# A Flamingo-like block on one core: time ramp as an addition, expert-major router logits, a new static order

### What is the reference?

```python
x = x + tanh(g_xattn[0]) * wkv(w, u, k=layernorm(x), v=ctx)      # recurrence over time
x = x + tanh(g_ffn[0])   * sign_ffn(layernorm(x), up, down, ...) # 256 -> 1024 -> 256, weights by sign
x = x + tanh(g_xattn[1]) * attention(layernorm(x), ctx, ...)     # keys: cached ctx and new
x = x + tanh(g_ffn[1])   * moe(layernorm(x), ...)

def wkv(...):            # step over t
    no = max(o, u + k_t); A = exp(o - no); E = exp(u + k_t - no)
    y = (A * p + E * v_t) / (A * q + E)
    no2 = max(w + o, k_t); A2 = exp(w + o - no2); E2 = exp(k_t - no2)
    p, q, o = A2 * p + E2 * v_t, A2 * q + E2, no2

def moe(x):              # shared expert and 7 routed ones, each 256 -> 256 -> 256
    out = expert(x, Ws1, Wsg, Ws2)          # silu(x @ w1) * (x @ wg) @ w2
    probs = softmax(x @ gate_w + gate_b)
    top 3 of probs + biases; their probs divided by their sum are the weights w_e
    return out + sum_e expert(x, W1[e], Wg[e], W2[e]) * w_e
```

### What does the change do?

1. The ramp. Before, TensorE added it while it turned the normalised rows: each of four transposes was followed by a matmul of a two-row operand (the split negative w by position) into the same place. Now a tile `ramp` (128 x 256, the position times max(w, 0)) is made once, and one addition of 128 x 512 puts it on the normalised rows before they are turned: on VectorE for group 0, on GpSimd for the other groups.
2. The logits. Before, twelve matmuls with the tokens as the stationary operand and eight columns of router weights moving gave them token-major. Now six matmuls with the router weights stationary and 256 tokens moving give them expert-major (8 x 256), ScalarE copies them to SBUF (into the tile of the rank comparisons), and two transposes turn them.
3. The table of ticks is new throughout: group 0 was placed first and the rest in the gaps.

```diff
-        w_raw = sb("w_raw", [2, D])
-        w_top = sb("w_top", [2, D], F32R)
-        w_row = sb("w_row", [2, D], F32R)
-        t_raw = sb("t_raw", [2, T])
-        t_row = sb("t_row", [2, T], F32R)
-        minus_row = sb("minus_row", [2, 1])
+        ramp = sb("ramp", [P, D])
+        time_col = sb("time_col", [P, 1])
+        logits_t = cmp[0:NE].rearrange("p a b c d -> p (a b c d)")
...
-                    sp.dma_start(w_raw[:], w_in.rearrange("(a d) -> a d", a=1).to_broadcast([2, D])).then_inc(s["ld_wrow"], 16)
+                    sp.dma_start(ramp[:], everywhere(w_in, D)).then_inc(s["ld_wrow"], 16)
...
                 for g in due("ktr", tick):
-                    pe.wait_ge(s["norm0"], g + 1)
-                    if g == 0:
-                        pe.wait_ge(s["wrow_ready"], 1)
+                    pe.wait_ge(s["ramped0"], 1)
+                    wait(pe, "ramped", g)
                     wait(pe, "xmh_ready", g - 1)
                     wait(pe, "xml_ready", g - 1)
-                    for c in range(C):
-                        for b in range(G):
-                            part = ktr_bank(g)[:, (c * G + b) * P:(c * G + b + 1) * P]
-                            nc.tensor.transpose(part, xwn[:, b, c * P:(c + 1) * P], ident[:])
-                            last = nc.tensor.matmul(part, w_row[:, c * P:(c + 1) * P], t_row[:], start=False, stop=True,
-                                                    skip_group_check=True)
-                    last.then_inc(s["ktr"], 1)
+                    transpose4(ktr_bank(g), xwn).then_inc(s["ktr"], 1)
...
-                    accumulate([(bank_out[:, b * NE:(b + 1) * NE], m[:, c, b * P:(b + 1) * P], w[:, c])
-                                for m, w in ((xmh, gate_hi), (xmh, gate_lo), (xml, gate_hi))
-                                for b in range(G) for c in range(C)], 0, 1).then_inc(s["logits"], 1)
+                    accumulate([(bank_out[0:NE, 0:N], w[:, c], m[:, c])
+                                for m, w in ((xmh, gate_hi), (xmh, gate_lo), (xml, gate_hi)) for c in range(C)], 0, 1).then_inc(s["logits"], 1)
+                for g in due("turn", tick):
+                    pe.wait_ge(s["logits_out"], g + 1)
+                    for b in range(G):
+                        last = nc.tensor.transpose(bank_out[:, b * NE:(b + 1) * NE], logits_t[:, b * P:(b + 1) * P], ident[0:NE, 0:NE])
+                    last.then_inc(s["turned"], 1)
...
+                for g in due("logits_out", tick):          # ScalarE
+                    act.wait_ge(s["logits"], g + 1)
+                    wait(act, "r_step", router_step(g - 1, "r_rank"))
+                    copy(logits_t, bank_out[0:NE, 0:N], "logits_out")
...
+                for i in due("ramp", tick):                # GpSimd
+                    g = i + 1
+                    pool.wait_ge(s["norm0"], g + 1)
+                    nc.gpsimd.tensor_tensor(xwn, xwn, ramp[:].unsqueeze(1).to_broadcast([P, G, D]), ALU.add).then_inc(s["ramped"], 1)
...
-                    nc.vector.tensor_scalar(w_raw[:], w_raw[:], 0.0, None, ALU.max).then_inc(s["wrow_step"], 1)
...
-                    nc.vector.scalar_tensor_tensor(w_row[:], f32(w_top[:]), minus_row[:], w_raw[:], ALU.mult,
-                                                   ALU.add).then_inc(s["wrow_ready"], 1)
+                    nc.vector.tensor_scalar(ramp[:], ramp[:], 0.0, time_col[:], ALU.max, ALU.mult).then_inc(s["wrow_ready"], 1)
...
+                for _ in due("ramp0", tick):               # VectorE
+                    dve.wait_ge(s["norm0"], 1)
+                    dve.wait_ge(s["wrow_ready"], 1)
+                    nc.vector.tensor_tensor(xwn, xwn, ramp[:].unsqueeze(1).to_broadcast([P, G, D]), ALU.add).then_inc(s["ramped0"], 1)
...
-                    dve.wait_ge(s["logits"], f + 1)        # r_logit
+                    dve.wait_ge(s["turned"], f + 1)
```

Of the table of ticks, some places of the first groups (one number a group, or, for `moe_lo`, `up`, `qkv`, `h1`, several):

```diff
-    "gates": (19,),
+    "gates": (29,),
-    "ktr": (20, 124, 273, 450, ...),
+    "ktr": (30, 138, 273, 456, ...),
-    "moe_lo": (102, 108, 113, 119, 123, 128, 133, 139, 144, 149, 154, 158, 162, 167, 191, 199, 207, 216, 221, 226,
-        228, 234, 236, 240),
+    "moe_lo": (87, 111, 117, 121, 130, 136, 141, 147, 151, 156, 168, 194, 197, 200, 206, 214, 217, 223, 227, 238,
+        243, 248, 252, 266),
-    "ytr": (75, 196, 361, ...),
+    "ytr": (81, 211, 353, ...),
-    "rstd2": (178, 316, ...),
+    "rstd2": (177, 306, ...),
-    "qkv": (201, 205, 210, 346, 349, 353, ...),
+    "qkv": (193, 196, 201, 326, 329, 335, ...),
-    "rstd3": (257, 408, ...),
+    "rstd3": (256, 405, ...),
-    "h1": (274, 284, 300, 317, ...),
+    "h1": (279, 289, 293, 322, ...),
-    "logits": (280, 465, 650, ...),
+    "logits": (274, 471, 656, ...),
+    "ramp0": (25,),
+    "ramp": (125, 210, 351, 531, 725, 903, 1086),
+    "logits_out": (280, 476, 661, 836, ...),
+    "turn": (288, 479, 664, 840, ...),
-    "r_logit": (286, 470, 656, ...),
+    "r_logit": (291, 485, 668, ...),
-    "out": (310, 324, 341, ...),
+    "out": (318, 345, 374, ...),
```

More of the change, by code:

```diff
@@ L16 @@
 AT = {
-    "ld_x": (0, 29, 114, 203, 368, 553, 733, 913),
+    "ld_x": (0, 28, 92, 218, 362, 542, 734, 917),
     "ld_wu": (1,),
-    "ld_v": (2, 111, 195, 358, 535, 710, 890, 1070),
-    "ld_gates": (7,),
+    "ld_v": (2, 82, 207, 352, 527, 718, 904, 1087),
+    "ld_gates": (6,),
     "ld_rows": (18,),
[L22 to L25, removed]
+    "ld_up": (3, 5, 10, 13),
@@ L26 @@
+    "ld_keys": (36, 212, 347, 545, 736, 900, 1083, 1259),
+    "ld_vals": (39, 229, 375, 575, 766, 934, 1113, 1287),
+    "ld_dn": (21, 22, 24, 27),
     "ld_att": (32, 33, 35),
[L27 to L34, removed]
-    "gates": (19,),
-    "scales": (36,),
-    "gate_hi": (80,),
@@ L38 @@
[L38 to L45, removed]
-    "moe_lo": (102, 108, 113, 119, 123, 128, 133, 139, 144, 149, 154, 158, 162, 167, 191, 199, 207, 216, 221, 226,
[7 rows of a table removed]
-    "ktr": (20, 124, 273, 450, 626, 806, 986, 1160),
-    "exp_a": (27, 148, 275, 452, 629, 809, 989, 1163),
@@ L56 @@
[L56 to L64, removed]
@@ L65 @@
-    "y_raw": (67, 192, 355, 522, 702, 882, 1062, 1242),
-    "y_first": (74, 194, 356, 534, 708, 888, 1068, 1243),
-    "ytr": (75, 196, 361, 546, 726, 906, 1086, 1250),
[12 rows of a table removed]
[L80 to L90, removed]
[10 rows of a table removed]
-    "qkv": (201, 205, 210, 346, 349, 353, 533, 538, 541, 713, 717, 721, 893, 897, 901, 1073, 1077, 1081, 1241, 1244,
[4 rows of a table removed]
@@ L106 @@
[L106 to L113, removed]
[9 rows of a table removed]
-    "xmh": (269, 438, 616, 796, 976, 1150, 1329, 1456),
@@ L124 @@
[L124 to L139, removed]
[4 rows of a table removed]
-    "tanh": (279, 293, 318, 332, 347, 383, 410, 431, 462, 480, 490, 512, 531, 555, 581, 602, 641, 653, 672, 687,
-        715, 735, 761, 782, 821, 833, 852, 867, 895, 915, 941, 962, 1001, 1013, 1032, 1047, 1075, 1094, 1115, 1136,
-        1175, 1187, 1206, 1227, 1258, 1271, 1293, 1320, 1339, 1348, 1367, 1390, 1402, 1423, 1438, 1451, 1463, 1472,
-        1491, 1506, 1515, 1524, 1533, 1542),
@@ L148 @@
-    "act": (283, 299, 323, 336, 350, 389, 413, 433, 466, 485, 497, 520, 536, 558, 582, 607, 645, 658, 676, 690, 716,
[7 rows of a table removed]
-    "gated": (296, 304, 326, 340, 370, 395, 417, 437, 471, 488, 500, 525, 537, 562, 590, 610, 648, 661, 678, 694,
-        719, 742, 770, 790, 828, 841, 858, 874, 899, 922, 950, 970, 1008, 1021, 1038, 1054, 1079, 1101, 1124, 1144,
-        1182, 1195, 1216, 1234, 1265, 1281, 1303, 1328, 1345, 1358, 1377, 1395, 1414, 1428, 1444, 1455, 1469, 1480,
-        1497, 1509, 1518, 1527, 1536, 1545),
@@ L160 @@
-    "ghi": (298, 307, 329, 343, 372, 396, 420, 441, 474, 492, 502, 529, 540, 564, 593, 613, 651, 664, 681, 700, 720,
-        744, 773, 793, 831, 844, 861, 880, 900, 924, 953, 973, 1011, 1024, 1041, 1060, 1080, 1103, 1127, 1147, 1185,
-        1198, 1219, 1237, 1267, 1282, 1306, 1332, 1346, 1361, 1380, 1398, 1416, 1429, 1446, 1458, 1470, 1482, 1499,
-        1510, 1519, 1528, 1537, 1546),
-    "glo": (301, 309, 333, 345, 380, 398, 423, 443, 477, 495, 505, 532, 542, 570, 599, 620, 654, 668, 684, 703, 723,
-        750, 779, 800, 834, 848, 864, 883, 903, 930, 959, 980, 1014, 1028, 1044, 1063, 1083, 1108, 1133, 1154, 1188,
-        1202, 1224, 1239, 1274, 1284, 1310, 1334, 1349, 1363, 1386, 1400, 1419, 1431, 1449, 1461, 1473, 1486, 1504,
-        1513, 1522, 1531, 1540, 1548),
@@ L168 @@
-    "out": (310, 324, 341, 376, 403, 426, 444, 451, 484, 504, 523, 549, 559, 588, 617, 630, 659, 675, 711, 729, 739,
-        768, 797, 810, 839, 855, 891, 909, 919, 948, 977, 990, 1019, 1035, 1071, 1089, 1098, 1122, 1151, 1164, 1193,
-        1209, 1253, 1262, 1286, 1307, 1331, 1338, 1354, 1371, 1393, 1413, 1430, 1442, 1454, 1462, 1479, 1495, 1508,
-        1517, 1526, 1535, 1544, 1549),
-    "acc": (319, 339, 348, 384, 409, 430, 448, 457, 493, 519, 530, 556, 569, 594, 623, 636, 667, 705, 714, 736, 749,
```

(120 more changed lines are left out.)

### Where does the old version spend its time?

One profiled execution on the slowest core, in us unless ns is written; L12 is line 12 of the kernel. 1 busy time (PEld: TensorE's weight loads), 2 busy tenths in 40 slices (PEclk: granted clock), 3 DMA queues, 4 the chain that ended last, 5 costly groups with the idle time before them and its releaser, 6 DMA issues.

```text
span 513.7 us, 9898 instructions
## 1 busy us (share of the span) xinstructions
PE 467.0 (91%) x3680; PEld 452.3 (88%) x3680; DVE 315.3 (61%) x698; ACT 235.8 (46%) x484; POOL 229.7 (45%) x264
## 2 busy tenths in 40 slices
PE   2063689999999999999999999999999999999996
PEld 1052577999999999999999999999999999999996
DVE  2849624965397556955397547954496626636654
ACT  3668255345624463445525463445534462433321
POOL 2799975423453344514553254514551352222331
PEclk9998699999999999999999999999999999999999
DMA  5991110020000200020000200010000000000000
GB/s 158 341 348 46 41 42 0 1 63 22 1 20 17 68 1 23 1 61 23 1 22 22 63 2 20 1 42 22 14 9 17 25 1 23 1 1 1 20 1 23
DMA packets 26644, 20.72 MB, mean 40 GB/s; under 512 B 2914, under 2 KB 26596, under 8 KB 26596
## 3 DMA queue, kind: packets, MB, share of 16 engines
q1 hardware_dynamic: 26596, 20.09, 13.0%
HBM read 17.98 MB, written 2.10 MB: 39 GB/s over the span
## 4 chain that ended last, share of the span: by engine, by line
PE 88%; DVE 3%; POOL 2%; ACT 2%; issue 2%; DMA 1%; SPq 1%; DVEq 0%; ACTq 0%
PE h L455 38%; PE side L455 24%; PE expert_out L455 20%; PE side L449 2%; POOL moe_lo L828 1%; PE side L477 1%; DMA gates_raw<-in_output_scale 1%; PE side L476 1%; PE side L486 1%; PE side L568 1%; DVE q_state L950 1%; DVE ea L958 1%; DVE ea L961 0%; DVE x L1092 0%; DVE down_row L919 0%
## 5 line engine op out<-in xcount | busy, mean ns | idle before, releaser
L849 POOL TENSOR_TENSOR gated_lo<-gated_lo_raw,gated_hi 128x512 fp32r<-128x512 f32 x64 | 87.8, 1372 | 130.2 <-ACT gated_hi L634 129.5
L455 PE MATMUL h<-xmh,moe_hi 128*128 128x256 f32 x512 | 84.9, 288 | 0.0
L455 PE MATMUL h<-xml,moe_hi 128*128 128x256 f32 x512 | 82.3, 283 | 0.0
L455 PE MATMUL h<-xmh,moe_lo 128*128 128x256 f32 x512 | 82.2, 283 | 0.0
L634 ACT ACTIVATE gated_hi<-gated_lo_raw 128x512 fp32r<-128x512 f32 x66 | 41.6, 631 | 71.0 <-DVE gated_lo_raw L1077 65.9
L455 PEld LDWEIGHTS h<-xml,moe_hi 128*128 128x128 f32 x512 | 70.6, 192 | 0.0
L455 PEld LDWEIGHTS h<-xmh,moe_lo 128*128 128x128 f32 x512 | 70.4, 191 | 0.0
L455 PEld LDWEIGHTS h<-xmh,moe_hi 128*128 128x128 f32 x512 | 70.3, 191 | 0.1
L1072 DVE SCALAR_TENSOR_TENSOR gated_lo_raw<-gated_lo_raw,h 128x512 f32<-128x512 f32 x64 | 43.4, 678 | 40.7 <-ACT gated_lo_raw L770 40.5
L1092 DVE SCALAR_TENSOR_TENSOR x<-expert_out,wgt,x 128x256 f32<-128x256 f32 x112 | 48.7, 476 | 31.6 <-PE expert_out L455 30.7
L770 ACT ACTIVATE gated_lo_raw<-h 128x512 f32<-128x512 f32 x64 | 38.0, 594 | 62.9 <-PE h L455 42.6
(11 more groups left out here) (199 smaller groups left out, 850.7 us busy)
## 6 DMA issues: line engine op xcount, KB each, us to landing
moe_lo_raw<-in_W SPq DMA_DIRECT2D x14, 256.0 KB, 6.5
xw<-in_x SPq DMA_DIRECT2D x8, 256.0 KB, 2.9
vT<-in_ctxT_in SPq DMA_DIRECT2D x16, 128.0 KB, 2.3
keys<-in_ctxT_in SPq DMA_DIRECT2D x16, 128.0 KB, 2.3
values<-in_ctx_in SPq DMA_DIRECT2D x8, 256.0 KB, 2.7
out<-x SPq DMA_DIRECT2D x8, 256.0 KB, 2.1
moe_lo_raw<-in_Wg SPq DMA_DIRECT2D x7, 256.0 KB, 6.4
up_sign_raw<-in_upT_in SPq DMA_DIRECT2D x4, 256.0 KB, 4.9
```

Of the source, the lines that this page charges most:

```text
L455: last = nc.tensor.matmul(dst, a, b, start=(part == 0 and i == 0), stop=(part == parts - 1 and i == len(steps) - 1), skip_group_check=True)
L849: nc.gpsimd.tensor_tensor(gated_lo[:, n % 2], act_buf[:, n % 2], f32(gated_hi[:, n % 2]), ALU.subtract).then_inc(s["glo_done"], 1)
```

### How fast was the old version?

| | before |
|---|---|
| median of 3 runs | 517.75 us |
| the profiled execution's own time | 515.61 us |
| its span | 513.7 us |
| TensorE matmuls, busy | 467.0 us (91%), 3680 |
| VectorE, busy | 315.3 us (61%) |
| ScalarE, busy | 235.8 us (46%) |
| GpSimd, busy | 229.7 us (45%) |
| DMA | 20.72 MB, mean 40 GB/s |
| mean granted TensorE clock | 0.985 |

### What was expected?

The prediction took TensorE, never idle from 120 to 505 us, as the bound there, but not in the opening. Ramp, logits and opening gave 517.75 - 10 - 2 - 3 = 502.7 us; predicted 503 us, range 497.5 to 509.

### Faster or slower?

Change in run time: -2.8%.

| | before | changed |
|---|---|---|
| median of the timed runs | 517.23 us (4 runs, 516.14 to 517.97) | 502.75 us (4 runs, 501.73 to 504.13) |
| the profiled execution's own time | 515.61 us | 501.74 us |
| its span | 513.7 us | 500.0 us |
| TensorE matmuls | 467.0 us busy, 3680 | 451.9 us busy, 3616 |
| GpSimd | 229.7 us busy | 235.4 us busy |

The ratio is 0.9724, 95% interval 0.9687 to 0.976: 14.5 us less by the medians, 13.7 us less by the spans of the two profiled executions. Of the four runs of the changed kernel two took 501.7 us with a mean granted clock of 0.990, two 503.8 and 504.1 us with 0.986; the profiled one is of the first kind, so single microseconds of a comparison of traces carry a doubt of about this size.

What follows compares the result with a forecast made beforehand.

Steps and rivals of the forecast that it cites:

- The ramp: Turn of the first layer's normalised rows: four plain transposes replace the 1.89 us set, 1.45 us saved per group, 10 us.
- The logits: Router logits: 1.24 us becomes 0.72 us plus 0.25 us for two small transposes; 0.25 us saved per group, 2 us.
- The added work: Ramp on GpSimd, about 1.4 us per group, fits its idle time; ScalarE's logits copy has expert matmuls beside it.
- The opening: Before TensorE is full: group 0's attention goes ahead, three weight subtractions later; might free 7 us, 3 us counted.
- The way to slower: TensorE waits per group for ramp, turned logit or gate product; opening 3 us longer; 525 us; chance of slower 0.02.

Runs made afterwards that it cites:

- a second kernel: Both changes of operations put into the kernel before, in its order, with the ramp's additions placed as with the ramp's change alone; 510.93 us, ratio 0.9893.

### Why was the prediction right?

The prediction gave 503 us in the range 497.5 to 509; 502.75 us was measured, and the main cause is the one that it named. TensorE is the limit from about 80 us on, and the change takes work from it there: between the third group's turn and the last expert product TensorE is busy without a gap in both kernels, for 425.72 us before and for 414.40 us after, 11.3 us less. With both changes of operations in the order of before, well placed, the kernel took 506.27 us against 517.35; with the new order and the operations of before it took 516.17 us against 516.76, no difference that can be measured. So about 11 of the 14.5 us come from the operations. That the sum met the median within 0.3 us is luck: its terms are off by more, in both directions, and the changed kernel's own runs are at 501.7 and at 504 us.

- **The ramp, forecast 7 x 1.45 = 10 us.** The size is right, by two small errors that cancel. Six turns of the normalised rows lie in the full stretch, not seven, and each gives 1.64 us, not 1.45: the set of four transposes and four two-row matmuls took 1.89 us, four transposes alone take 0.44, and the eight matmuls behind it no longer take 0.19 us more than elsewhere. With the ramp's change alone the stretch was 9.92 us shorter. With the eight instructions kept but grouped, four transposes and then four two-row matmuls, the set took 1.03 us, so 0.9 of the 1.45 us was the alternation of the two and 0.6 us the two-row matmuls themselves.
- **The logits, forecast 8 x 0.25 = 2 us.** 1.9 us. The six wide matmuls took 0.69 us (forecast 0.72) and the two small transposes 0.22 us (forecast 0.25), so the pieces alone save 0.33 us a group against the 1.24 us of before. The products behind them were left out of the forecast: the one behind the small transposes takes 1.63 instead of 1.44 us, the one behind the twelve narrow matmuls had taken 1.53, and so 0.24 us remains. These errors cancel too.
- **The added work is off TensorE's path.** True of the changed kernel: the addition took 1.29 us a group on GpSimd (forecast 1.4), and TensorE waits for nobody from 100 to 480 us. It is a property of the places, not of the work. With the logits' change alone, and its small transposes right before the expert product that shares their bank, TensorE waited 0.4 us in each of six groups and the kernel took 518.23 us, slower than before. With the ramp's change alone, GpSimd stood waiting at its addition, in front of weight subtractions and norm steps, for 0.90 and 2.20 us in the opening, and the full stretch began 4.4 us later. No more than 1.8 us of that go with the places (with the same places a second kernel's stretch began 1.8 us late), the rest mostly with a lower granted clock in the profiled execution. The kernel still gained (508.70 us).
- **The opening, forecast 3 us.** 2.45 us. Its first half was right: group 0's attention no longer stands behind the second group's turn. It starts 4.85 us earlier, not the 7 that the forecast allowed, and GpSimd's weight subtractions are in the chain before it, 8.88 us of them in one run. What takes back the other half was not in the forecast. The attention's own 44 matmuls take 0.4 us more (7.79 against 7.41), and from its end to the expert input the chain takes 2.0 us more (16.26 against 14.24 us). It holds no weight subtraction there. It runs from 71 to 77 us through the second group's feed-forward (a difference on VectorE, copies on ScalarE, matmuls of 0.75 and 2.17 us on TensorE), which stands before the first group's expert input. That this place costs the 2.0 us is read from one trace; no run moves it.
- **The way to slower, waits of TensorE in every group.** It did not happen in the changed kernel. It did in the kernel with the logits alone, where waits of 3.6 us were more than the 1.65 us of TensorE work that it saved.
- **What the order is worth** is less sure than the sum. On the operations of before it gave nothing measurable: that trace's stretch began 1.3 us earlier but was 2.1 us longer, with eight matmuls more in it (about 1 us) and a granted clock of 0.66 from 85 to 90 us. On the new operations it gave 3.8 us by the traces (2.95 us earlier and 0.86 us shorter, though again with eight matmuls more: 1.5 us of idle TensorE are gone), 3.5 us by the medians, 0.9724 against 0.9803 as ratios to the kernel before, whose intervals just touch (0.9760 and 0.9758).

### What carries over to other kernels?

Where one engine has no gaps, count its time by the starts of the steps in the chain, the follower included, and look for steps that take several times what the same instructions take elsewhere: here four transposes took 0.44 us, and 1.89 us once each had a small matmul behind it. Move such work to an idle engine, or at least put matmuls of few rows next to each other. Give each new operation of a static order a place by what may stand behind it: a step of 0.2 us right before the product that waits for its result costs a round trip to another engine (0.4 us in each of six groups here), and a waiting step on an in-order engine holds up all behind it. Better places for the same operations, with one product in between and the additions moved behind the small norm steps, made the kernel 4.7 us faster by the medians, 3.8 us by the traces. Look at the granted clock in the opening before you put a late start down to a place: here most of 2.6 of the 4.4 us went with the clock.

### What did the hardware show beyond what was expected?

- Alternating 128-row transposes with two-row matmuls on TensorE costs: 0.26 and 0.25 us a piece at a granted clock of 1.00, against 0.11 and 0.15 us with the four transposes first and the four matmuls behind them (0.44 and 0.59 us for four). The Trainium skill, "TensorE: Matmul & The Clock Gate", section "Back-to-back issue gap", gives a spacing by the number of columns alone, about 81 ns for 128 in a stream of weight loads and matmuls; these traces show that the neighbour counts as well, and plain transposes in a row took 0.11 us here.
- The step behind pays too: an expert product of twelve took 1.63 us behind the two small transposes (operands of eight rows) and behind a two-row matmul, 1.44 us elsewhere. What counts is the number of rows, not transpose against matmul: behind four transposes of 128 rows such a product took 1.43 us, and behind the six logits' matmuls (128 rows, eight stationary columns) 1.43 us as well. So in these traces this cost came at changes between operands of 128 rows and of two or eight. Why is not shown.
- The granted clock fell to 0.50, the level of 1.2 GHz, from 50 to 55 us in the changed kernel, after TensorE had been idle from 45 to 50 us. The clock table in the section "Part 1: The HAM clock gate" of the Trainium skill's page "TensorE: Matmul & The Clock Gate" says that an idle engine goes to this level; the trace agrees. Windows of the changed kernel:

```profile
45.00:50.00 5.00, 0.00 (x0) 0.00 (x0) 4.89 (x14) 1.85 (x4) 4.65 (x5) 0.70 0.01 2
50.00:55.00 5.00, 2.28 (x9) 1.91 (x10) 2.12 (x4) 3.25 (x6) 4.92 (x7) 0.50 0.01 3
```

- In the trace of the new order alone the clock was 0.66 from 85 to 90 us, although TensorE had been busy for 4.48 of the 5 us before and was full in it. The kernel with the ramp alone had 0.68 from 70 to 75 us, with TensorE busy for 3.86 of the 5 us before and 4.02 in it, where the kernel with both changes and the same program up to there had 1.00. No run here shows why.
